# Feed-forward of a transformer block as Strassen's seven products in chunks

**Profiler page.** The page is one execution under the profiler, slowest core; times in us unless marked ns, Lnnn a source line. Parts: engine busy times, 40 slices in busy tenths (PEclk is TensorE's granted clock), DMA queues, the critical chain, the costliest instruction groups (busy, mean ns, idle before and its releaser), DMA issues.

```text
span 1824.3 us, 22480 instructions; the slowest of 8 cores (1821.5 to 1824.3 us)
## 1 busy us (share of the span) xinstructions
PE 1787.1 (98%) x8338; PEld 809.6 (44%) x8506; DVE 645.3 (35%) x802; ACT 527.7 (29%) x539; POOL 162.0 (9%) x278
## 2 busy tenths in 40 slices
PE   7999999999999999999999999999999999999998
PEld 3444444444444444434444444444444444444444
DVE  5435666666656555588620000000000030210315
ACT  0135556555555555672221111111110000000001
POOL 3001000000010011010000000000000000000011
PEclk9999999999999999999999999999999999999999
DMA  8945334333354335385866454544544585565876
GB/s 142 171 82 87 76 67 79 70 68 74 71 98 70 64 57 74 61 132 144 243 160 100 78 78 73 81 73 78 79 72 69 77 169 78 99 104 75 157 128 178
DMA packets 73177, 179.32 MB, mean 98 GB/s; under 512 B 23484, under 2 KB 23536, under 8 KB 70768
## 3 DMA queue, kind: packets, MB, share of 16 engines
q0 software_dynamic: 32240, 115.94, 42.0%
q1 hardware_dynamic: 39680, 59.85, 12.5%
q10 hardware_dynamic: 1152, 2.10, 0.5%
HBM read 255.40 MB, written 27.32 MB: 155 GB/s over the span
## 4 chain that ended last, share of the span: by engine, by line
PE 95%; DMA 1%; issue 1%; DVE 1%; DVEq 1%; ACT 1%; POOL 0%; ACTq 0%; POOLq 0%
PE ps L821 23%; PE ps L792 23%; PE ps L484 12%; PE ps L493 12%; PE ps L488 6%; PE ps L635 6%; PE ps L695 5%; PE ps L762 5%; PE ps L781 2%; PE ps L664 1%; DMA W<-p2n 1%; DMA W<-wvc 0%; DVE X L1085 0%; ACT X L915 0%; PE ps L837 0%
## 5 line engine op out<-in xcount | busy, mean ns | idle before, releaser
L792 PE MATMUL ps<-X,W 128*128 128x512 bf16 x1881 | 412.5, 379 | 2.1
L821 PE MATMUL ps<-W,H 128*128 128x512 bf16 x1865 | 410.0, 379 | 2.5 <-DMA W<-p2n 0.5
L1085 DVE TENSOR_TENSOR X<-X 128x1024 f32<-128x1024 f32 x224 | 274.4, 1225 | 244.3 <-ACT X L915 237.1
L915 ACT ACTIVATE X<-ps,neg_b 128x1024 bf16<-128x1024 f32 x256 | 284.3, 1112 | 247.2 <-PE ps L695 228.0
L792 PEld LDWEIGHTS ps<-X,W 128*128 128x128 bf16 x1920 | 187.9, 98 | 226.5
L821 PEld LDWEIGHTS ps<-W,H 128*128 128x128 bf16 x1904 | 186.2, 98 | 225.3 <-issue 0.9
L1167 DVE TENSOR_TENSOR X<-ps,bo_bc 128x512 f32<-128x512 f32 x24 | 16.6, 691 | 670.4 <-PE ps L821 668.7
L493 PE MATMUL ps<-W,H 128*128 128x512 bf16 x747 | 185.0, 379 | 1.7 <-DMA W<-wvc 0.3
L958 ACT ACTIVATE H<-ps,b_sb 128x1024 bf16<-128x1024 f32 x64 | 71.2, 1113 | 353.2 <-PE ps L792 347.6
L635 PE MATMUL ps<-X,H 128*128 128x512 bf16 x507 | 151.2, 379 | 2.3 <-ACT X L915 1.7
L695 PE MATMUL ps<-X 128*128 128x512 bf16 x470 | 140.6, 379 | 1.1 <-DVE nprod L1027 0.4
(11 more groups left out here) (127 smaller groups left out, 1084.9 us busy)
## 6 DMA issues: line engine op xcount, KB each, us to landing
W<-p1t POOLq DMA_DIRECT2D x62, 512.0 KB, 5.7
W<-p2n POOLq DMA_DIRECT2D x60, 512.0 KB, 8.3
H<-xtc POOLq DMA_DIRECT2D x16, 512.0 KB, 36.5
W<-wqt POOLq DMA_DIRECT2D x16, 512.0 KB, 7.9
xpieces<-xn SPq DMA_DIRECT2D x32, 256.0 KB, 4.2
xbo_scr<-xpieces SPq DMA_DIRECT2D x32, 256.0 KB, 4.4
H<-xbo_scr SPq DMA_DIRECT2D x8, 1024.0 KB, 6.6
x_scr<-H SPq DMA_DIRECT2D x8, 1024.0 KB, 5.0
```

What stands on the lines that cost most here:

```text
L792: ins = t.matmul(bank[b0 + c], wslab[ring(ho)][:, half(i, 128)], X[:, i * 1024 + c * 512:i * 1024 + (c + 1) * 512], start=(i == 0), stop=( ...
L821: ins = t.matmul(bank[s], hid[k][:, half(s, 128)], w[:, half(i, 512)], start=(k == 0), stop=(k == (31 if p == 3 and s == 7 else 63)))
L915: a.activation(out=pbuf[n % 3], in_=pair[turn(h, tc) % 2], func=AF.Exp, bias=neg_b[:, h:h + 1]).then_inc(a_exp, 1)
L1085: v.tensor_add(acc, acc, pbuf[n % 3]).then_inc(d_acc, 1)
```

**Starting point.**

| What | Value |
|---|---|
| median time of the runs | 1827.55 us |
| fastest run | 1825.3 us |
| profiled execution: span of its slowest core (its own time) | 1824.3 us |
| span of the other cores in it | 1821.5 to 1823.8 us |
| PE busy | 1787.1 us, 98% of the span |
| DVE, ACT, POOL busy | 35%, 29%, 9% |
| first matmul of the feed-forward starts | 930.84 us |
| last matmul group starts | 1813.85 us |
| granted TensorE clock, mean of the slowest core | 0.998 |
| PE share of the chain that ended last | 95% |

**Computes.**

```python
x = _layernorm(x + _L0_attn_ref(x, ...), axis=-1)        # x: (4, 2048, 2048)
x = _layernorm(x + _L0_ffn_ref(x, ...), axis=-1)

def _L0_ffn_ref(x, proj1, proj1_bias, proj2, proj2_bias, gate_w):
    h = jax.nn.gelu(jnp.einsum('lne,he->lnh', x, proj1) + proj1_bias, approximate=False)
    out = jnp.einsum('lnh,eh->lne', h, proj2) + proj2_bias   # H = 8192, E = 2048
    return out
```

**Modification.** Seven products for each pair of quadrants.

Both matrix products of the feed-forward become Strassen's scheme (in Winograd's form): rows and columns are halved, seven products of half-size blocks with sums of blocks on either side replace eight, and sums of the products give the four quadrants of the result. The hidden columns are taken in 8 chunks of 1024. A "unit" is one load of weights (128 x 4096 in bf16, 64 in all), half of them for hidden columns ("h") and half for output columns ("o"); h units of the next chunk's start are put between those of one chunk and its o units. A "round" is one set of seven products in four PSUM banks, two rounds in flight. An h round has 7 x 8 matmuls of 512 columns, an o round 7 x 8 of 256 columns. VectorE forms three of the five weight sums of each unit (two in one instruction), GpSimd the in-place differences of two blocks for units 3 to 59. VectorE also forms the sums of hidden blocks and adds the products; ScalarE copies three of the partial results. The residual, with the bias of the second product added, stays in SBUF as the accumulator of the output.

```diff
...
+UNITS = [("h", 0, j) for j in range(4)]
+for _c in range(8):
+    if _c > 0:
+        UNITS += [("h", _c, j) for j in range(1, 4)]
+    if _c < 7:
+        UNITS += [("h", _c + 1, 0)]
+    UNITS += [("o", _c, j) for j in range(4)]
+ROUNDS = []
+for _n, (_kind, _c, _j) in enumerate(UNITS):
+    if _kind == "h":
+        ROUNDS.append(("h", [(0, 0, _n)]))
+    else:
+        for _g in range(2 if _c < 7 else 1):
+            ROUNDS.append(("o", [(2 * _g + k, _j, _n) for k in range(2)]))
+for _t in (2, 3):
+    for _e in (0, 2):
+        ROUNDS.append(("o", [(_t, _e + k, 60 + _e + k) for k in range(2)]))
+NR = len(ROUNDS)
+R_END = NR - 8
...
+def by_pool(n):
+    return 3 <= n < 60
...
+BANK_OF = {3: 0, 5: 0, 4: 1, 2: 1, 7: 2, 1: 3, 6: 3}
...
+        def weights(n, m):
+            if UNITS[n][0] == "h":
+                return {1: pair_sums(n)[:, 1], 2: pair_sums(n)[:, 0], 3: raw(n)[:, 3],
+                        4: raw(n)[:, 1], 5: one_sum(n), 6: raw(n)[:, 2], 7: raw(n)[:, 0]}[m]
+            return {1: pair_sums(n)[:, 0], 2: raw(n)[:, 2], 3: raw(n)[:, 1], 4: raw(n)[:, 3],
+                    5: raw(n)[:, 0], 6: pair_sums(n)[:, 1], 7: one_sum(n)}[m]
+        Xv = X[:].rearrange("p (i c) -> p i c", c=1024)
+        x11, x12 = Xv[:, 0:8, 0:512], Xv[:, 0:8, 512:1024]
+        x21, x22 = Xv[:, 8:16, 0:512], Xv[:, 8:16, 512:1024]
+        xs4, xs1, xs3 = [H[:, o:o + 4096].rearrange("p (i c) -> p i c", c=512)
+                         for o in (8192, 49152, 53248)]
+        x_side = {1: xs1, 2: x11, 3: xs3, 4: xs4, 5: x22, 6: x12, 7: x21}
...
+        def hid_side(q, m):
+            p = hid_p[q % 5].rearrange("p (b c) -> p b c", b=2)
+            return {1: p[:, 1], 2: p[:, 0], 3: hid(q)[:, 3], 4: hid(q)[:, 1], 5: hid_s[q % 5],
+                    6: hid(q)[:, 2], 7: hid(q)[:, 0]}[m]
...
+            for s in range(8):
+                e.wait_ge(a_x1, s + 1)
+                x = xb[s % 3]
+                e.tensor_tensor(x, x, b2v, ALU.add).then_inc(g_b2, 1)
+                e.wait_ge(g_b2, s + 1)
+                xh = x.rearrange("p (e h c) -> p e h c", h=2, c=256)
+                to, of = (0, 1) if s < 4 else (1, 0)
+                e.tensor_tensor(xh[:, :, to], xh[:, :, to], xh[:, :, of],
+                                ALU.add).then_inc(g_x1, 1)
...
+            for n in range(3, 64):
+                if n < 63:
+                    e.wait_ge(pe_m7, final_round(n - 3) + 1)
                 else:
-                    e.wait_ge(pe_p2, n - 5)
-                slab(G_P2 + n, p2n[n // 16][n % 16])
-                if n == 57:
-                    e.wait_ge(pe_p2, 52)
-                    for i in range(4):
-                        load(p2_late[i], p2n[3][12 + i], s_wl[i])
-            for s in range(8):
-                e.wait_ge(d_nm2, s + 1)
-                e.tensor_scalar(r2[2][s], r2[2][s], ln_rs[s][:], ln_nm[s][:],
-                                ALU.mult, ALU.add).then_inc(g_out, 1)
+                    e.wait_ge(pe_m7, final_round(59) + 1)
+                load_unit(n)
+                if by_pool(n - 1):
+                    b = raw(n - 1).rearrange("p (a b) c -> p a b c", b=2)
+                    k = 0 if UNITS[n - 1][0] == "h" else 1
+                    e.wait_ge(d_w, n)
+                    e.tensor_tensor(b[:, :, k], b[:, :, k], b[:, :, 1 - k],
+                                    ALU.subtract).then_inc(g_w, 1)
...
+            def product(r, m, k0=0, k1=4):
+                kind, cells = ROUNDS[r]
+                dst = fbank(r, BANK_OF[m])
+                fresh = m in (3, 4)
+                if kind == "h":
+                    w = weights(cells[0][2], m)
+                    for i in range(8):
+                        ins = t.matmul(dst, w[:, half(i, 128)], x_side[m][:, i],
+                                       start=fresh and i == 0, stop=True, skip_group_check=True)
+                    return ins
+                q = 4 * UNITS[cells[0][2]][1]
+                for kp in range(k0, k1):
+                    for k, (tp, _, n) in enumerate(cells):
+                        ins = t.matmul(dst[:, half(k, 256)], hid_side(q + kp, m)[:, half(tp, 128)],
+                                       weights(n, m)[:, half(kp, 256)],
+                                       start=fresh and kp == 0 and k == 0, stop=True,
+                                       skip_group_check=True)
+                return ins
+            def m4(r):
+                if r < 2:
+                    t.wait_ge(d_r1, 26 + 4 * r)
+                elif is_h(r - 2):
+                    t.wait_ge(a_h, 2 * n_h(r - 2) + 2)
+                else:
+                    t.wait_ge(d_cd, n_o(r - 2) + 1)
+                n = max(x[2] for x in ROUNDS[r][1])
+                t.wait_ge(d_w, n + 1)
+                if by_pool(n):
+                    t.wait_ge(g_w, n - 2)
+                if not is_h(r):
+                    t.wait_ge(d_hs, 4 * UNITS[unit_of(r)][1] + 4)
+                product(r, 4).then_inc(pe_m4, 1)
+            def m3(r):
+                if r < 2:
+                    t.wait_ge(d_r1, 25 + 4 * r)
+                product(r, 3).then_inc(pe_m3, 1)
+            def m1(r):
+                t.wait_ge(d_t, r + 1)
+                product(r, 1).then_inc(pe_m1, 1)
+            def m2(r):
+                t.wait_ge(a_s4, r + 1)
+                product(r, 2).then_inc(pe_m2, 1)
+            def m5(r):
+                product(r, 5).then_inc(pe_m5, 1)
+            def m67(r):
+                t.wait_ge(a_u, r + 1)
+                product(r, 6)
+                product(r, 7).then_inc(pe_m7, 1)
...
+            for r in range(2, NR):
+                if r == R_END:
+                    m67(r - 1)
+                    t.wait_ge(a_h, 2 * n_h(r - 2) + 2)
+                    t.wait_ge(d_w, unit_of(r) + 1)
+                    t.wait_ge(g_w, 57)
+                    t.wait_ge(d_hs, 31)
+                    product(r, 4, 0, 3)
+                    product(r, 3, 0, 3)
+                    t.wait_ge(d_hs, 32)
+                    product(r, 4, 3, 4).then_inc(pe_m4, 1)
+                    product(r, 3, 3, 4).then_inc(pe_m3, 1)
+                elif r > 2:
+                    m4(r)
+                    m3(r)
+                    m67(r - 1)
+                else:
+                    t.wait_ge(a_h, 2)
+                    t.wait_ge(d_w, 3)
+                    m3(r)
+                    m67(r - 1)
+                m1(r)
+                m2(r)
+                m5(r)
+            m67(NR - 1)
...
+            def s4_copy(r):
+                a.wait_ge(pe_m4, r + 1)
+                if r >= 3:
+                    a.wait_ge(d_t, r - 1)
+                a.activation(out=s4(r), in_=fbank(r, 1), func=AF.Copy).then_inc(a_s4, 1)
+            def u_copy(r):
+                a.wait_ge(pe_m1, r + 1)
+                if r >= 2 and not is_h(r - 2):
+                    a.wait_ge(d_ab, n_o(r - 2) + 1)
+                a.activation(out=fbank(r, 2), in_=fbank(r, 3), func=AF.Copy).then_inc(a_u, 1)
...
+            def c_copy(r):
+                a.wait_ge(pe_m5, r + 1)
+                if r >= 2 and is_h(r - 2):
+                    a.wait_ge(d_f, n_h(r - 2) + 1)
+                c1 = 512 if r < 2 else 1024
+                a.activation(out=sc_buf[r % 2][:, 0:c1], in_=fbank(r, 0, c1 // 512),
+                             func=AF.Copy).then_inc(a_c, 1)
...
+            def gelus(r):
+                a.wait_ge(d_f, n_h(r) + 1)
+                hidden_free(r)
+                h = hid(n_h(r))
+                a.activation(out=h[:, 2:4], in_=every_other(r, 0), func=AF.Gelu,
+                             bias=bias(r, 0)).then_inc(a_h, 1)
+                if r < 2:
+                    a.activation(out=h[:, 1], in_=fbank(r, 3), func=AF.Gelu,
+                                 bias=bias(r, 1)).then_inc(a_h, 1)
...
+            for r in range(2, NR):
+                if r == R_END:
+                    gelus(r - 1)
+                if r > 2:
+                    s4_copy(r)
+                if is_h(r - 1) and r != R_END:
+                    gelus(r - 1)
+                u_copy(r)
+                if is_h(r):
+                    c_copy(r)
...
+            def unit_sums_a(n):
+                b = raw(n)
+                v.wait_ge(s_w[3 if n == 63 else n % 3], 16 if n == 63 else 16 * (n // 3 + 1))
+                if n >= 2:
+                    if n < 62:
+                        r = final_round(n - 2)
+                        v.wait_ge(pe_m5 if is_h(r) else pe_m7, r + 1)
+                    else:
+                        v.wait_ge(pe_m7, final_round(59) + 1)
+                one, two = (b[:, 1:2], b[:, 2:4]) if UNITS[n][0] == "h" else (b[:, 2:3], b[:, 0:2])
+                v.tensor_add(pair_sums(n), two, one.to_broadcast([128, 2, 1024]))
+            def unit_sums_b(n):
+                ins = v.tensor_add(one_sum(n), raw(n)[:, 3], raw(n)[:, 0])
+                if by_pool(n):
+                    ins.then_inc(d_w, 1)
+            def unit_sums_c(n):
+                if by_pool(n):
```

(246 more changed lines are left out.)

295 lines of the change are left out of this document (121 added, 174 removed).

**After the run.** The edit cost 7.5% of the run time.

The changed kernel takes 1964.92 us (median), and its ratio to the kernel before is 1.0753 (95% interval 1.0734 to 1.0772): 7.5% slower. One of its four runs and two of the four of the kernel before were in a slower state of the chip (2093 to 2158 us); the ratio and the 1827.55 us before are of the others.

| What | Before | After |
|---|---|---|
| span of the slowest core | 1824.3 us | 1961.3 us |
| PE busy | 1787.1 us, 98% | 1757.7 us, 90% |
| DVE busy | 35% | 59% |
| POOL busy | 9% | 23% |
| granted TensorE clock, mean of the slowest core | 0.998 | 0.960 |

A forecast was written before the change was run, and what follows sets the result against it. The prediction took TensorE to bound the feed-forward stage. From 1827 us it took 107 for removed matmuls and added 68 for waits through GpSimd and 10 for start and end: 1798 us, range 1745 to 1868.

The forecast's parts named there:

- The way to a loss that the forecast named as the strongest: Feed-forward: slow VectorE bf16 sums slow GpSimd; hidden rounds close after some 16 us, time about 1875 us; slower by over 2%: 0.22.
- the forecast's span: GpSimd's difference over 2048 columns in a hidden round: 1.4 to 2 ns a column, 3.2 to 4.4 us.
- this loop: Waits in a hidden round, from products 6 and 7 before to the next product 4: 13.4 to 14.7 us instead of 12.1.
- the start and the end of the feed-forward: Sums on the activations at the start and the longer last blocks: some 5 us each, 10 us in the sum.
- The 107 us that the seven products take away: Feed-forward matmuls: about 885 us before, 774 + 4 us after, so 107 us are removed.
- the loop through GpSimd: Waits for GpSimd's differences: 40 to 80 us behind hidden rounds, 0 to 14 behind output rounds; 68 us in the sum.

**Why the prediction was wrong.**

The time is 1965 us instead of the 1798 us forecast, and outside the range; it lies on the slower side, which was given a chance of 0.22. The way to a loss that the forecast named as the strongest is not what happened: it had VectorE's bf16 sums as slow as its float32 ones (1.22 us for 1024 columns) and GpSimd slowed by them, and came to 1875 us. The sums ran twice as fast (1.22 us for 2048 columns), GpSimd's 4.1 us lay inside the forecast's span, and the time was longer still.

**The main cause of the slower kernel** is GpSimd's in-place difference of two weight blocks, 4.1 us for each of 57 units, on the way to the next products. With these differences on VectorE and nothing else changed the kernel took 1832.05 us instead of 1965.54 us, 133 us less, and came within 0.5% of the kernel before (both with plain copies in place of the transposing DMAs, which alone changed nothing: 1965.54 against 1964.92 us). It acts in three ways.

1. *TensorE waits for it.* The forecast had this loop: products 6 and 7 of the round before, VectorE's finish, two weight sums, GpSimd's difference, next product 4; it closes after 13.4 to 14.7 us (the terms it lists add up to 13.2 to 14.4) where the matmuls take 12.1. Measured: 14.55 us, with GpSimd at 4.11 us (forecast 3.2 to 4.4) and VectorE at 1.22 and 0.68 us for 2048 and 1024 bf16 columns (forecast 1.9 us for both). This step was right. With the wait moved behind the five products of a hidden round that do not read the difference, which takes the stops between hidden rounds away, the time fell to 1906.43 us, some 60 us less (its runs differ: 49 to 71).
2. *VectorE stands still while GpSimd works.* This is the step that the forecast lacked: it put nothing for VectorE's sums of the hidden blocks beside GpSimd's 4.1 us, and thought only of GpSimd being slowed by VectorE. A hidden sum of 0.68 us took 4.10 us and ended 0.55 us behind GpSimd's instruction. TensorE stood for 3.96 us before the first output round of each chunk, and for 3.0 us in the second output round, behind VectorE; with the differences on VectorE the first of these stops was 1.10 us and the second was gone. With GpSimd set to work for nobody, beside a VectorE that formed all differences, the stop of 1.10 us grew to 2.85 and the time from 1832.05 to 1851.82 us. The Trainium skill, "SBUF — State Buffer", section "SBUF: two separate sides", says that VectorE and GpSimd hold a shared pair of ports as "an exclusive lock, not a bandwidth split", against VectorE instructions with two SBUF inputs. By that rule the hidden sums, with two SBUF inputs, have to wait for GpSimd's end, and the trace agrees: 4.10 us instead of 0.68.
3. *Many stops cost more than their length.* The forecast priced a stop at its length. Behind many of them the granted clock fell to its lower level (1.2 instead of 2.4 GHz) for some us: sixteen matmuls of 512 columns took 5.30 us instead of 3.62, and the mean granted clock of the six middle chunks was 0.95. The stops of one middle chunk add up to 16.1 us; by that, an estimate, some 97 of the 138.5 us lost in the six are stops and some 40 the slower pace. With overwritten matmuls run during the stops, the clock there was 1.00 and the time fell from 1965.54 to 1927.44 us, 38 us, the waits and the rounds' distance of 14.55 us unchanged. A middle chunk fell from 120.3 to 114.8 us on average.

**Why the saving did not come out even without GpSimd.** The forecast gave the start and the end of the feed-forward 5 us each. This is the other step that failed, and by the numbers the larger one. The changed kernel loses 43.8 us in the first chunk and 71.9 us in the last one, 115.7 us in all where 8.8 us stood behind the last matmul before. With the differences on VectorE it is still 29.1 and 64.7 us, and a further 27.4 us in the six chunks between (1.1 us of wait for the hidden sums and 1.4 us for the GELU at each change from hidden to output rounds, and small ones). That sum is 121 us. The stage of 893.5 us before had only 116 us above the 777.7 us of the new matmuls, so that kernel takes 1832 us, no gain. In the first chunk TensorE waits 6.9 us for ScalarE's copy behind the layer norm and then, in the changed kernel, 10.4 us for the load of the fourth unit, VectorE's sums of it and GpSimd's difference. In the last chunk each unit is used after 6 us instead of 12, and VectorE's sums for it stop TensorE for 4.1 us twice, its other sums for 3.3 to 4.4 us four times; the granted clock there is 0.83. These causes of the losses at the two ends are read from the trace; no run changed them, nor is it shown how much of the end is clock and how much is waits.

**The matmuls.** The 107 us that the seven products take away were right: the output rounds' matmuls of 256 columns start 109 ns apart, and the six middle chunks of the kernel with VectorE's differences take 610.7 us for 583.3 us of matmuls.

**The sum of the miss.** Forecast 68 us for the loop through GpSimd, measured 138.5 in the six middle chunks; forecast 10 us for both ends, measured 106.9 above the 8.8 before. So the forecast was 70.5 us too low for the middle and 96.9 for the ends, together 167 us, which is the distance from 1798 to 1965. GpSimd's differences hold 111 of the 138.5 us in the middle and 22 of the 106.9 at the ends. That the loop came out right was therefore not enough.

**What to carry to other kernels.**

Work handed to GpSimd is not beside VectorE but in its way, where VectorE's sums read both inputs from SBUF: before it is moved there, compare its length there with VectorE's own (here 4.1 against 1.2 us) and ask what VectorE is to do in that time. Place a wait before the first instruction that reads the data, and follow one full turn of the loop of waits in microseconds, at the changes between kinds of rounds too, not only in the steady part. A saving of 107 us that needs a fine weave of engines has to be set against its start and its end, and a regular stop of TensorE costs its length and often some of the clock behind it.

**What the runs showed of the hardware.**

- GpSimd's subtraction of 2048 columns with two bf16 inputs took 4.08 to 4.11 us; an addition of 2048 float32 columns (L565) took 4.50 us with no such sum of VectorE beside it and 4.77 us on average. VectorE's of bf16 took 1.22 us. The Trainium skill, "GPSIMD Engine Reference", section "Elementwise — side-by-side cycle accounting", has 4497 ns for an addition of 2048 float32 columns and a ratio of 1.96 to VectorE; for bf16 inputs the ratio here is 3.4, since VectorE is twice as fast on bf16 (2048 columns in 1.22 us, as 1024 of float32) and GpSimd hardly faster (4.1 against 4.5 us).
- VectorE's additions with one input in PSUM and one in SBUF took 1.22 us also while GpSimd was at work; sums with both inputs in SBUF that began beside a running GpSimd instruction stood still until it ended. It goes the other way round too: a VectorE sum of 1.75 us that was already under way when GpSimd began its float32 addition kept its length, and the addition took 5.37 us instead of 4.50.
- Stops of 2.2 us, coming back every 14.55 us, were enough to lose the full clock at times: one stretch of hidden rounds in the middle had 5.30 us for sixteen matmuls behind some of them and 3.61 us behind others. Filling all but 0.4 us of such a stop kept the full clock.
